# Full-array convolution, another placement table, long rows in the last phase and an earlier scatter in a Mamba + mixture-of-experts kernel

## What was changed

The convolution uses the full array, one block of 128 channels and one bank at a time; the host no longer pairs the channels. The placement tables of all engines have other values. In the last phase a partition holds four consecutive rows of 256 floats, where it held four rows that lie 128 apart. The scatter of an expert's results waits for each pair of 128-row blocks, where it waited for all of them.

```diff
-PE_AT = dict(x=(0.0, 0.0, 0.3, 0.6), c=1.6, dt=(2.0, 2.0, 2.6, 3.6), under=(1.0, 1.3), y=(2.3, 3.0, 3.3, 4.3),
-             out=(4.6, 4.6, 5.3, 5.6), u=(5.6, 6.0, 6.0, 6.3, 6.6, 7.0, 7.3, 7.3), conv=(8.0, 8.0, 8.3, 8.6, 9.6,
-             10.3, 10.6, 11.0), xn=(11.6, 12.3), route=12.6, logits=15.6, z=(13.0, 13.3, 13.6, 13.6, 14.0, 14.0,
-             15.0, 15.0), skip=(14.3, 15.3))
+PE_AT = dict(x=(0.0, 0.3, 0.3, 0.6), c=1.6, dt=(1.6, 2.0, 2.3, 3.0), under=(1.0, 1.3), y=(2.6, 3.0, 3.6, 4.3),
+             out=(4.3, 5.3, 5.6, 5.6), u=(6.0, 6.0, 6.0, 6.3, 6.6, 7.0, 7.0, 7.3), conv=(7.6, 8.0, 8.3, 8.6, 8.6,
+             9.0, 9.3, 9.6, 10.0, 10.3, 10.6, 10.6, 11.0, 11.0, 11.3, 11.6), xn=(12.0, 12.0), route=12.3,
+             logits=14.6, z=(12.6, 12.6, 13.0, 13.0, 13.3, 13.6, 14.0, 14.3), skip=(14.6, 14.6))
...
-              u=(6.3, 6.8, 7.3, 7.3), conv=(8.8, 9.3, 11.3, 11.6), silu=13.6, x1=(6.3, 7.8, 8.0, 9.3), row=(7.6,
+              u=(6.3, 6.6, 7.0, 7.6), conv=(9.6, 10.3, 11.3, 11.8), silu=12.6, x1=(6.8, 6.8, 7.3, 9.0), row=(7.6,
...
-POOL_AT = dict(dt=(9, 9, 12, 12, 13, 15), root=8)
+POOL_AT = dict(dt=(10, 10, 11, 12, 13, 15), root=8)
...
-            def convolve(g, pair, k):
+            def convolve(g, m, k):
                 if k == 0:
-                    bank("conv", g, 2 * pair, [(halo_put, g, None), (u_copied, g, 2 * pair + 1)])
-                    bank("conv", g, 2 * pair + 1)
-                    pe.sem_inc(pe_waited, 1)
-                for half in range(2):
-                    rows = slice(half * HP, (half + 1) * HP)
-                    out = front("conv", 2 * pair + half)
-                    for part in range(2):
-                        m = 2 * pair + part
-                        mm = pe.matmul(out[part * HP:(part + 1) * HP, :], conv_d[rows, m, k, rows], u[rows, m, k:k + CH],
-                                       start=k == 0, stop=k == TAPS - 1, skip_group_check=True)
-                    if k == TAPS - 1:
-                        mm.then_inc(conv_made.sem, 1)
+                    bank("conv", g, m, [(halo_put, g, None), (u_copied, g, m)])
+                mm = pe.matmul(front("conv", m), conv_d[:, m, k, :], u[:, m, k:k + CH],
+                               start=k == 0, stop=k == TAPS - 1, skip_group_check=True)
+                if k == TAPS - 1:
+                    mm.then_inc(conv_made.sem, 1)
...
                 def scatter(e, par):
                     if e.per or e.base:
                         wait(pool, added, e * (16 * KT))
-                    wait(pool, given, (e + 1) * PAIRS)
-                    pool.sem_inc(waited, 1)
+                        pool.sem_inc(waited, 1)
                     for q in range(KT):
+                        if q % 2 == 0:
+                            wait(pool, given, e * PAIRS + (q // 2 + 1))
+                            pool.sem_inc(waited, 1)
                         pool.indirect_dma_start(
...
         def rows_of(t, c):
-            return t.rearrange("(c q p) d -> c p q d", q=Q, p=P)[c.value()]
+            return t.rearrange("(c p q) d -> c p q d", q=Q, p=P)[c.value()]
```

More of the change, by code:

```diff
@@ L14 @@
 DP = 96
-PE_AT = dict(x=(0.0, 0.0, 0.3, 0.6), c=1.6, dt=(2.0, 2.0, 2.6, 3.6), under=(1.0, 1.3), y=(2.3, 3.0, 3.3, 4.3),
-             out=(4.6, 4.6, 5.3, 5.6), u=(5.6, 6.0, 6.0, 6.3, 6.6, 7.0, 7.3, 7.3), conv=(8.0, 8.0, 8.3, 8.6, 9.6,
-             10.3, 10.6, 11.0), xn=(11.6, 12.3), route=12.6, logits=15.6, z=(13.0, 13.3, 13.6, 13.6, 14.0, 14.0,
-             15.0, 15.0), skip=(14.3, 15.3))
-ACT_AT = dict(sum=(0.6, 0.8), x=1.3, c=1.6, dt=(2.0, 2.3, 2.8, 3.6), exp=(3.3, 4.3, 4.6, 5.3), ln=5.8, halo=2.8,
-              u=(6.3, 6.8, 7.3, 7.3), conv=(8.8, 9.3, 11.3, 11.6), silu=13.6, x1=(6.3, 7.8, 8.0, 9.3), row=(7.6,
-              8.3, 10.0, 10.8), xn=(11.3, 12.3), z=(13.3, 13.8, 14.3, 15.6), skip=(14.6, 15.6), exps=14.8,
-              logits=15.8, probs=15.8)
-DVE_AT = dict(gate=(2.6, 3.0, 3.6, 4.0), add=(5.3, 6.0), norm=6.0, logits=13.6, probs=15.6)
-POOL_AT = dict(dt=(9, 9, 12, 12, 13, 15), root=8)
+PE_AT = dict(x=(0.0, 0.3, 0.3, 0.6), c=1.6, dt=(1.6, 2.0, 2.3, 3.0), under=(1.0, 1.3), y=(2.6, 3.0, 3.6, 4.3),
+             out=(4.3, 5.3, 5.6, 5.6), u=(6.0, 6.0, 6.0, 6.3, 6.6, 7.0, 7.0, 7.3), conv=(7.6, 8.0, 8.3, 8.6, 8.6,
+             9.0, 9.3, 9.6, 10.0, 10.3, 10.6, 10.6, 11.0, 11.0, 11.3, 11.6), xn=(12.0, 12.0), route=12.3,
+             logits=14.6, z=(12.6, 12.6, 13.0, 13.0, 13.3, 13.6, 14.0, 14.3), skip=(14.6, 14.6))
+ACT_AT = dict(sum=(0.6, 1.0), x=1.0, c=1.6, dt=(1.8, 2.3, 2.6, 3.3), exp=(3.0, 3.3, 4.6, 5.6), ln=5.8, halo=0.8,
+              u=(6.3, 6.6, 7.0, 7.6), conv=(9.6, 10.3, 11.3, 11.8), silu=12.6, x1=(6.8, 6.8, 7.3, 9.0), row=(7.6,
+              9.6, 10.6, 11.0), xn=(12.0, 12.3), z=(12.8, 13.3, 13.8, 14.6), skip=(14.6, 14.8), exps=13.8,
+              logits=15.8, probs=15.3)
+DVE_AT = dict(gate=(2.6, 3.3, 4.0, 4.0), add=(5.6, 6.0), norm=6.0, logits=12.6, probs=14.0)
+POOL_AT = dict(dt=(10, 10, 11, 12, 13, 15), root=8)
 class Count:
@@ L110, in mamba_phase @@
     PARTS = dict(x=M, u=KD, conv=TAPS, z=KD, out=2)
[L111 to L115, removed]
+    order = [(name, j // PARTS.get(name, 1)) for _, _, j, name in uses if j % PARTS.get(name, 1) == 0]
     assert len(order) % 2 == 0
@@ L495, in _ @@
                     project_u(first, 0, m, k)
-            for pair in range(M // 2):
+            for m in range(M):
                 for k in range(TAPS):
-                    convolve(first, pair, k)
+                    convolve(first, m, k)
             for m in range(M):
@@ L506, in _ @@
                     project_u(first + 1, 1, m, k)
-            for pair in range(M // 2):
+            for m in range(M):
                 for k in range(TAPS):
-                    convolve(first + 1, pair, k)
+                    convolve(first + 1, m, k)
             for m in range(M):
@@ L1720, in host_layout @@
     a["xT"] = xT
-    a["W_dt"], a["W_out"] = g["W_dt"], g["W_out"]
-    paired = np.arange(DI).reshape(DI // (2 * P), 2, 2, P // 2).transpose(0, 2, 1, 3).reshape(DI)
-    a["W_in"] = np.concatenate([g["W_in"][:, :DI][:, paired], g["W_in"][:, DI:]], axis=1)
+    a["W_in"], a["W_dt"], a["W_out"] = g["W_in"], g["W_dt"], g["W_out"]
     w_x = np.zeros((DI, DP + R), np.float32)
@@ L1727, in host_layout @@
     a["W_r"] = np.ascontiguousarray(g["router_weight"].T)
-    a["conv_w"], a["A_log"] = np.ascontiguousarray(g["conv_w"][paired]), g["A_log"]
+    a["conv_w"], a["A_log"] = g["conv_w"], g["A_log"]
     for n in ("conv_b", "b_dt", "D_param"):
```

## The program it belongs to

```python
# x: (8, 2048, 256) f32; D_MODEL 256, D_INNER 512, D_STATE 16, D_CONV 4, 16 experts, F 1024
# part 1: a Mamba layer (selective scan), residual, layer norm
u, z = jnp.split(x @ W_in, 2, axis=-1)
up = jnp.pad(u, ((0, 0), (K - 1, 0), (0, 0)))
for k in range(K):                       # causal depthwise convolution, K = 4 taps
    y = y + up[:, k:k + L, :] * conv_w[:, k]
uc = silu(y + conv_b)
dt_r, Bm, Cm = jnp.split(uc @ W_x, [DT_RANK, DT_RANK + D_STATE], axis=-1)
dt = softplus(dt_r @ W_dt + b_dt)
h = exp(dt * A) * h + (dt * uc) * Bm     # scan over time, 16 states
y = (einsum(h, C) + uc * D_param) * silu(z)
x = _layernorm(x + y @ W_out)
# part 2: experts that choose their tokens, residual, layer norm
_, idx = jax.lax.top_k(logits.T, top_k)  # 16 experts, 1024 tokens each
h = gelu(einsum('ecd,efd->ecf', xn[idx], fc1_weight) + fc1_bias)
y = einsum('ecf,edf->ecd', h, fc2_weight) + fc2_bias
output = zeros.at[flat_idx].add(y * gates)   # then divided by the sum of gates
x = _layernorm(x + output)
```

## Baseline

| | before |
|---|---|
| profiled execution, time | 5212.99 us |
| its span | 5211.2 us |
| TensorE (PE) busy | 4368.3 us (84%) |
| PE weight loads (PEld) | 2584.0 us (50%) |
| VectorE (DVE) busy | 3943.1 us (76%) |
| ScalarE (ACT) busy | 3406.1 us (65%) |
| GpSimd (POOL) busy | 3823.3 us (73%) |
| mean granted clock of TensorE | 0.934 |
| DMA | 322.84 MB, 62 GB/s |
| waits between 500 and 3900 us: POOL for PE's turning of `h` | 442.1 us |
| the same: DVE scan for ACT's decay | 236.3 us |

### One profiled run, no edit

The page is one execution under the profiler, slowest core; times in us unless marked ns, Lnnn a source line. Parts: engine busy times, 40 slices in busy tenths (PEclk is TensorE's granted clock), DMA queues, the critical chain, the costliest instruction groups (busy, mean ns, idle before and its releaser), DMA issues. The chain is left out here.

```text
span 5211.2 us, 81149 instructions
## 1 busy us (share of the span) xinstructions
PE 4368.3 (84%) x25822; PEld 2584.0 (50%) x25822; DVE 3943.1 (76%) x4983; ACT 3406.1 (65%) x5548; POOL 3823.3 (73%) x1388
## 2 busy tenths in 40 slices
PE   6888888888888888888888888888871499999990
PEld 3544454454544454454454444545541266666660
DVE  4889888888888988898888898889877633433325
ACT  5878787787778877887878787778760123332225
POOL 2888888888778888887878888888850177777753
PEclk9999999999999999998999999999995699999995
DMA  1111111111111111121111111111111133333328
GB/s 58 57 50 58 51 50 62 60 62 50 58 51 50 58 50 51 62 69 53 50 58 50 51 58 50 50 63 60 61 42 22 45 76 73 80 71 73 75 44 265
DMA packets 172985, 322.84 MB, mean 62 GB/s; under 512 B 36776, under 2 KB 142444, under 8 KB 151708
## 3 DMA queue, kind: packets, MB, share of 16 engines
q1 hardware_dynamic: 127004, 266.34, 15.3%
q0 software_dynamic: 28672, 34.69, 4.1%
q10 hardware_dynamic: 16896, 16.78, 0.9%
HBM read 246.28 MB, written 71.47 MB: 61 GB/s over the span
## 5 line engine op out<-in xcount | busy, mean ns | idle before, releaser
L971 POOL TENSOR_TENSOR sb_h<-sb_dtu,sb_b_row 128x2048 f32<-128x2048 f32 x512 | 2316.9, 4538 | 708.5 <-PE hT_ps L439 503.0
L826 DVE TENSOR_TENSOR_SCAN sb_h<-da_ps,sb_state,sb_h 128x512 f32<-128x512 f32 x1536 | 1898.8, 1270 | 188.3 <-ACT da_ps L659 184.0
L439 PEld LDWEIGHTS hT_ps<-sb_ident,sb_h 128*128 128x128 f32 x8208 | 924.1, 145 | 1280.6 <-issue 608.9
L439 PE MATMUL hT_ps<-sb_ident,sb_h 128*128 128x128 f32 x8208 | 1284.6, 289 | 321.9 <-ACT sb_chT L669 265.4
L659 ACT ACTIVATE da_ps<-sb_dt,sb_a_neg 128x512 f32<-128x512 f32 x2050 | 1404.8, 688 | 190.8 <-DVE sb_h L826 186.1
L669 ACT ACTIVATE sb_chT<-hT_ps,sb_cT 128x512 f32<-128x512 f32 x1026 | 700.4, 683 | 370.6 <-PE hT_ps L439 367.5
L842 DVE SCALAR_TENSOR_TENSOR sb_yT<-hT_ps,sb_cT,sb_yT 128x512 f32<-128x512 f32 x1026 | 755.9, 737 | 125.5 <-PE hT_ps L439 107.6
L826 DVE TENSOR_TENSOR_SCAN sb_h<-da_ps,sb_h 128x512 f32<-128x512 f32 x512 | 605.0, 1212 | 121.0 <-ACT da_ps L659 95.3
L449 PE MATMUL sum_ps<-sb_chT,sb_ident 64*64 64x512 f32 x4104 | 603.7, 658 | 109.8 <-ACT sb_chT L669 108.2
L1569 POOL DMA_INDIRECT rows_x<-sb_give,sb_idx x128 | 434.7, 3396 | 113.7 <-ACT sb_give L1434 74.5
L1375 PE MATMUL o_ps<-sb_w,sb_hT 128*128 128x256 f32 x2048 | 452.1, 380 | 0.0
(11 more groups left out here) (172 smaller groups left out, 5224.3 us busy)
## 6 DMA issues: line engine op xcount, KB each, us to landing
sb_b_row<-b_rows SPq DMA_DIRECT2D x130, 1024.0 KB, 4.6
sb_w<-in_W SPq DMA_DIRECT2D x32, 1024.0 KB, 6.3
rows_table<-sb_row SPq DMA_DIRECT2D x33, 544.0 KB
sb_xT<-in_xT SPq DMA_DIRECT2D x34, 512.0 KB, 4.1
sb_xk<-in_x SPq DMA_DIRECT2D x33, 512.0 KB, 4.3
rows_x<-sb_xk SPq DMA_DIRECT2D x33, 512.0 KB
sb_x_f<-rows_x SPq DMA_DIRECT2D x32, 512.0 KB, 5.2
out<-sb_out_f ACTq DMA_DIRECT2D x32, 512.0 KB, 5.6
```

The lines of the kernel that those rows point to most:

```text
L439: t = pe.transpose(hT_ps[:, 0 if q in ON_ACT else 1, m * P:(m + 1) * P], h[:, slot, m, q * P:(q + 1) * P], ident[:])
L826: dve.tensor_tensor_scan(h[:, n % 4, m, :], da_ps[:, m % 2, :], h[:, n % 4, m, :], before, ALU.mult, ALU.add).then_inc(scanned.sem, 1)
L971: pool.tensor_tensor(h[:, n % 4], dtu[:, slot], b_row[:, n // GN % 2, n % GN, :].unsqueeze(1).to_broadcast([P, M, CH]), ALU.mult).then_inc ...
```

## Forecast, written ahead of the run

It took no single engine to bound the first phase, four waiting for each other in turn, and PE to pace the experts. 5219.6 + 55 - 15 - 11 = 5249 us; it predicted 5245, range 5165 to 5325.

## Timing with the edit

The edit saved 3.1% of the run time.

The change made the kernel faster: 5061.2 us (median of 4, 5058.4 to 5063.6) against 5221.9 us for the kernel before on the same chip. The ratio is 0.9686, 95% interval 0.9657 to 0.9715: 3.1%, 161 us between the medians. The forecast was 5245 us, slightly slower.

The account below looks back on a forecast made before the run.

Parts of the forecast that it names:

- the new tables may win or lose a little; I take 55 us for the first phase: First phase: 75 us of unabsorbed convolution work, eased by one bank and smaller pieces, tables about neutral; 55 us longer.
- The added work of the full-array convolution: First phase, convolution steps: 7.5 us more PE work per chunk, up to 5.2 fitting PE's waits, 2.3 paid, 75 us in all.
- strongest way to the other side: First phase: smaller pieces and new placement absorb all added PE work, some waits shrink, about 5180 us; faster by over 0.5%: 0.28.
- No engine alone sets the pace: First phase: PE, DVE, POOL and ACT busy 2965, 2989, 2769 and 2690 of 3400 us, waiting for each other in turn.
- The scatter: End of the experts: six of the last expert's eight scatters, all issued after its last pair, can go earlier; 11 us off.
- The long rows: Last phase, 33.9 MB in 121 us at 280 GB/s: stretches of 4 KB in place of 1 KB take 15 us off.

## Looking back

### Why the prediction was wrong

**The main cause, stated outright.** The gain comes from the new placement tables. With these tables, the new last phase and the new scatter, and the convolution still in quarters, the kernel ran at 0.972 of the time before; with all of the change it ran at 0.969. The two ends account for some 16 us (0.3%) of that, so the tables are worth some 2.5%. The full-array convolution alone, in the old places, made the kernel 2.1% slower. The tables removed waits in which ScalarE stood, in its program order, at a copy whose input another engine had not yet made, while the decay that VectorE's scan needed lay behind it. VectorE's idle time fell by 125 us in a stretch of the first phase that became 139 us shorter. Its waits for the decay fell from 236 to 55 us by the profile, but 123 us of the 236 are one long wait per chunk beside ScalarE's Silu operations; it kept its length (4.4 and 4.2 us) and ends with TensorE now. The rest is the gain: per chunk, the other waits for a decay fell from 3.8 to 1.9 us and those for TensorE's turned `h` from 3.3 to 1.7 us. Moving one pair of places back (ScalarE's copy of the turned rows from step 12.0 to 11.3, TensorE's turn from 12.0 to 11.6), with no other work changed, cost 1.9%, 97 us. That waits of this kind cost time is shown; how the gain is divided among the some thirty entries that moved stays open.

**The step that failed: "the new tables may win or lose a little; I take 55 us for the first phase".** The forecast gave the tables no price of their own, put them at nothing either way, and so had the first phase 55 us longer. The phase ended 138 us shorter. The rows for a bound were at hand in the profile before. VectorE was idle for 411 us of 3400 us in the first phase, 236 us of that in its scan's waits for ScalarE, and ScalarE waited at copies for the `dt` projection, the scales and the turned rows (46, 39 and 32 us). These are waits that a change of order can take away, and the diff moved just these entries. The size could not be read so easily, since the long wait of 123 us beside the Silu operations did not go. Two halves of the tables, put back one at a time, cost 1.1% (steps 0 to 7) and 1.7% (steps 12 to 15). The sum, 2.8%, is near the whole gain, but costs of this kind do not simply add: the one pair alone cost 1.9%, and the half that holds it 1.7%.

**The added work of the full-array convolution: the size was right, its cost was not.** The forecast was 7.5 us more TensorE work per chunk, and the trace has 7.4 us. It took gaps of 1.3 us in each of four steps as room for 5.2 us of it, and the other 2.3 us per chunk as paid, 75 us. With the pieces bunched as in the old places, steps 8 to 11 lengthened by 4.6 us per chunk, more than that. With one or two products in each gap, all else as before, they lengthened by 0.5 us and the kernel by 0.4%, 22 us. So the sum of the gaps in a step is the wrong measure. Pieces of one or two products between two turns of `h` were nearly free here; four in a row held up the next turn for 3.60 us and were not. The forecast named smaller pieces and new places that take in the whole added work as its strongest way to the other side, with 5180 us; that case nearly came true, and the tables won a further 120 us.

**"No engine alone sets the pace".** Half right. VectorE needs about 6.0 us for a step when nothing delays it, and steps 9 and 10 ran at that both before (6.0 us) and after (6.2 and 6.0 us). In those steps TensorE has room, and the change won nothing there; it won where VectorE was kept waiting.

**The scatter: right.** 11 us were forecast. The experts' stretch fell from 1002.7 to 990.8 us, 11.9 us, with TensorE's busy time unchanged (952 us in both). Six scatters, 1.86 us apart, now run before the last pair, which is 11.2 us; no run put the scatter back alone.

**The long rows: mis-sized.** 15 us were forecast, and the last phase fell from 105.7 to 101.9 us, 3.8 us. The packets of the store queue fell from 16,896 to 4,608, but the rate over the phase rose only from 302 to 310 GB/s. The low 280 GB/s that the forecast read held the stretch before the phase too, in a window that began at 5090 us, 15 us before the phase's first root. The Trainium skill's "DMA: Bandwidth & Descriptors" (Specifications) puts line rate at transfers from 512 B and a core's share of HBM near 358 GB/s; the traces agree with the first in so far as pieces of 1 KB moved nearly as fast as pieces of 4 KB. The means of 302 and 310 GB/s lie under the second figure, though single slices of 2.6 us after the change reached 423 GB/s. Why the rate rose so little was not tested.

### What to carry to other kernels

Where several engines pass work round a loop, find the engine whose busy time is nearest the length of a step, and add up what it waits for: that sum bounds what a better order can win, and it can be larger than any change in the work. Compare such sums by step as well as by releaser: a long wait can keep its length and change only the engine that it is put down to. Place a helper operation on the consuming engine after the place where its producer is due, not before it; an engine that stands at a copy delays all that lies behind it, and in the one pair that was tested the wait came back enlarged (1.97 us at the copy, 3.1 us per chunk in the end). Work added to an engine with room costs little when each piece fits between two operations of the loop, and much when the pieces stand together.

### What the runs showed of the hardware

- A wait of ScalarE of 1.97 us had a second price through TensorE's clock. After idle stretches of 1.70 and 1.97 us the granted clock went from 1.00 to 0.50, that is from 2.4 to 1.2 GHz, for some 7 us, and the router's products, eight small ones (sixteen records), took 3.60 us, where they took 1.96 us in the kernel after. There the clock fell as well, after 2.25 us of idle time, but behind these products and for some 3.4 us. Over the whole run the median record of these products took 374 ns, against 263 ns in the kernel after, so most chunks show it. The Trainium skill's "TensorE: Matmul & The Clock Gate" (What's actually happening) says that the clock is granted by recent activity; by that rule, the trace agrees. That the fall came earlier because of the earlier wait was not tested by itself.
- Four 64x64 products on the four quarters took together about the time of one full product: 286.1 us for 272 such groups, 1.05 us each, against 536.3 us for 544 products on the full array, 0.99 us each. The diagonal blocks need only two of the four quarters' weights, so about half the time is to be expected (the ratio is 0.53). The Trainium skill's "TensorEngine Tiling (Array Packing)" (Overview) describes the 64x64 mode as four independent tiles, and the trace agrees. The saved 250 us of TensorE time were worth nothing measurable to the kernel: 0.972 of the time before in quarters, 0.969 on the full array.
- A switch of ScalarE to another function table and back cost little more than the two loads, 1.28 us each: in the kernel after, the operation before the first load ends at 2121.51 us, the load runs from 2121.53 to 2122.81, and the next operation starts at 2122.82.
- The lower mean clock of the kernel before (0.934, against 0.948) goes with its idle TensorE: it was busy for 87% of the first phase (500 to 3900 us) before and for 92% (500 to 3761 us) after.
